# Scatter-adds with a relaxed wait, placed ahead of the gathers in GpSimd's order

**Profiler page.** The page is one execution under the profiler, slowest core; times in us unless marked ns, Lnnn a source line. Parts: engine busy times, 40 slices in busy tenths (PEclk is TensorE's granted clock), DMA queues, the critical chain, the costliest instruction groups (busy, mean ns, idle before and its releaser), DMA issues. The chain is left out here.

```text
span 2271.8 us, 39741 instructions
## 1 busy us (share of the span) xinstructions
PE 1866.2 (82%) x9913; PEld 1339.7 (59%) x9916; DVE 1291.0 (57%) x2823; ACT 550.6 (24%) x1031; POOL 1331.0 (59%) x1226
## 2 busy tenths in 40 slices
PE   1770688888999999999998699999796878888786
PEld 1660455555555555656565577777563467777675
DVE  3798444444455555555555799999666334334343
ACT  0654111111111111111111233322132234334342
POOL 0212677777777777777774577765400166556555
PEclk9999999999999999999999899999896699899998
DMA  4405777777777777777775466653332177877776
GB/s 151 139 6 194 233 238 235 230 234 231 236 237 235 232 230 234 236 233 233 231 237 176 140 221 222 220 169 111 115 131 98 41 159 147 170 158 136 172 134 105
DMA packets 163107, 413.96 MB, mean 182 GB/s; under 512 B 22797, under 2 KB 26894, under 8 KB 161018
## 3 DMA queue, kind: packets, MB, share of 16 engines
q0 software_dynamic: 86784, 262.32, 44.8%
q1 hardware_dynamic: 62862, 125.54, 16.2%
q10 hardware_dynamic: 13420, 25.65, 3.0%
HBM read 317.47 MB, written 95.95 MB: 182 GB/s over the span
## 5 line engine op out<-in xcount | busy, mean ns | idle before, releaser
L1546 POOL DMA_INDIRECT gathered<-gather_table,src_col x784 | 749.9, 956 | 288.4 <-issue 227.7
L1578 PE MATMUL ps_sum<-gathered,one_hot 128*128 128x512 f16 x1952 | 458.9, 382 | 83.3 <-DMA gathered<-gather_table,src_col 44.5
L1660 DVE TENSOR_SCALAR one_hot<-iota,tile_start,dst_col 128x128 bf16 x976 | 248.1, 342 | 244.0 <-issue 243.8
L1578 PEld LDWEIGHTS ps_sum<-gathered,one_hot 128*128 x1952 | 175.7, 98 | 325.2 <-issue 142.5
L1648 DVE TENSOR_TENSOR acc<-acc,ps_sum x245 | 168.3, 687 | 243.1 <-PE ps_sum L1578 241.0
L933 POOL DMA_INDIRECT rows<-token_rows,take_from x100 | 99.6, 996 | 215.9 <-POOLq L526 149.4
L944 POOL DMA_INDIRECT out<-y,add_to x96 | 155.3, 1618 | 104.7 <-DMA out<-y,add_to 68.2
L156 PE MATMUL ps_qv<-w_qkv_thi,xn_tlo 128*128 128x512 f32 x392 | 172.5, 440 | 0.0
L156 PE MATMUL ps_h<-x_thi,w_t 128*128 128x256 f32 x848 | 162.4, 285 | 1.4 <-DVE x_tlo L1041 1.4
L156 PE MATMUL ps_qv<-w_qkv_thi,xn_thi 128*128 128x512 f32 x392 | 153.8, 392 | 0.0
L156 PE MATMUL ps_qv<-w_qkv_tlo,xn_thi 128*128 128x512 f32 x392 | 153.5, 392 | 0.0
(11 more groups left out here) (319 smaller groups left out, 3741.1 us busy)
## 6 DMA issues: line engine op xcount, KB each, us to landing
w_parts<-w_two SPq DMA_DIRECT2D x32, 512.0 KB, 3.6
w_t<-w_parts SPq DMA_DIRECT2D x16, 1024.0 KB, 8.9
token_rows<-rows_d SPq DMA_DIRECT2D x7, 1799.0 KB, 7.5
gathered<-gather_table,src_col POOLq DMA_INDIRECT x784, 3.8
q_rows<-q ACTq DMA_DIRECT2D x49, 256.0 KB, 3.8
proj_rows<-q_rows SPq DMA_DIRECT2D x49, 256.0 KB, 3.9
x_rows_b<-in_x SPq DMA_DIRECT2D x48, 256.0 KB, 3.9
proj_t<-in_x SPq DMA_DIRECT2D x48, 256.0 KB, 3.7
```

The costliest lines, as they stand in the source:

```text
L1546: pool.indirect_dma_start(ring[:, g, e, :, :].rearrange("p a d -> p (a d)"), None, table, bass.IndirectOffsetOnAxis(src_col[:, at:at + 1], ...
L1578: last = pe.matmul(ps_sum[:, half, :], one_hot[:, half, e, :], ring[:, g, e, part, :], start=e == 0 and part == 0, stop=e == GE - 1 and pa ...
L1660: last = dve.tensor_scalar(one_hot[:, half, e, :], iota[:, :], start, dst_col[:, bass.ds(at * GE + e, 1)], ALU.add, ALU.is_equal)
```

**Timings so far.**

| what | value |
|---|---|
| time, median of 3 runs | 2272.48 us (2272.34 to 2272.9) |
| time of the profiled execution | 2273.55 us |
| its span | 2271.8 us |
| mean granted TensorE clock | 0.956 |
| PE busy | 1866.2 us (82%) |
| GpSimd busy | 1331.0 us (59%) |
| `ps_x_e` turning, PE, x432 | 73.8 us, idle before 79.3 us, most of it for DMA `rows` |
| gathers into `rows`, L933, x100 | 99.6 us, 996 ns each |
| scatter-adds into `out`, L944, x96 | 155.3 us, 1618 ns each, idle before 104.7 us |
| `ps_x_e` turning of a pair, in the chain | 1.31 us (x8) |
| granted clock, 1928 to 1934 and 1934 to 1940 us | 0.73 and 0.70 |

**Computes.**

```python
xn = layernorm(x)
logits = xn @ Wg                                  # [6250, 8]
top_logits, top_idx = top_k(logits, 2)
cw = sum(one_hot(top_idx, 8) * softmax(top_logits)[..., None], axis=-2)
for e in range(8):
    h = silu(xn @ W1[e]) @ W2[e]                  # 512 -> 256 -> 512
    out = out + cw[:, e:e+1] * h
x = x + out
```

**Patch.** The routing stage computes a table `landed_before`: for a pair that is the first or second of an expert, 16 times its number, for all others 16 times one less. The scatter-adds of pair g (for g from 2 to 47) wait until `added` has this value, instead of 16 g: within an expert they wait for the pairs up to g-2, at an expert's head for those up to g-1. And in GpSimd's order the scatter-adds of pair g stand ahead of the gathers of pair g+2, where they stood behind them.

```diff
@@ route
+                by_pair = pair_no[:, :].rearrange("p (g a) -> p g a", a=1).broadcast_to([1, PAIRS, NEXP])
+                step(dve.tensor_tensor(since[:, :, :], by_pair, starts[0:1, :].rearrange(
+                    "p (a e) -> p a e", a=1).broadcast_to([1, PAIRS, NEXP]), ALU.subtract))
+                step(dve.tensor_scalar(at_head[:, :, :], since[:, :, :], 0.0, None, ALU.is_equal))
+                step(dve.scalar_tensor_tensor(at_head[:, :, :], since[:, :, :], 1.0, at_head[:, :, :],
+                                              ALU.is_equal, ALU.max))
+                step(dve.tensor_reduce(heads[:, :], at_head[:, :, :], AX_X, ALU.max))
+                step(dve.tensor_tensor(enough[:, :], pair_no[:, :], heads[:, :], ALU.add))
+                step(dve.tensor_scalar(landed_before[:, :], enough[:, :], 1.0, 16.0, ALU.subtract, ALU.mult))
@@ experts, GpSimd
                 def add(g, index, half):
+                    enough = 16 * g
+                    if isinstance(g, int) and g > 1:
+                        enough = pool.value_load(landed_before[0:1, g:g + 1], min_val=16, max_val=16 * PAIRS)
                     for n in (0, 1):
                         pool.wait_ge(y_set[n], g + 2)
                         if n == 0 and (not isinstance(g, int) or g > 0):
                             for m in (0, 1):
-                                pool.wait_ge(added[m], 16 * g)
+                                pool.wait_ge(added[m], enough)
@@
                 for g in range(SURE):
+                    add(g, add_to[:, 2 * g:2 * g + 2], g % 2)
                     take(g + 2, take_from[:, 2 * g + 4:2 * g + 6])
-                    add(g, add_to[:, 2 * g:2 * g + 2], g % 2)
```

More of the change, by code:

```diff
@@ L451, in route @@
     bounds = keep("bounds", [1, NEXP + 1], I32)
+    landed_before = keep("landed_before", [1, PAIRS], I32)
     w1_t = [keep(f"w1_t{b}", [P, 2, C, FF], F32R) for b in (0, 1)]
@@ L495, in route @@
         token_no = sb("token_no", [P, 2], F32)
+        pair_no = sb("pair_no", [1, PAIRS], F32)
         unreal = sb("unreal", [P, 1], F32)
@@ L508, in route @@
             acc[:, 26 + n // 4, n % 4 * TILES:(n % 4 + 1) * TILES] for n in range(8))
+        since, at_head = (acc[0:1, t, 0:PAIRS * NEXP].rearrange("p (g e) -> p g e", e=NEXP) for t in (28, 29))
+        heads, enough = acc[0:1, 30, 0:PAIRS], acc[0:1, 31, 0:PAIRS]
         ps_x = [ps(f"ps_x{b}", [P, 512]) for b in range(3)]
@@ L551, in _ @@
                           allow_small_or_imprecise_dtypes=True).then_inc(const_set, 1)
+                pool.iota(pair_no[:, :], [[1, PAIRS]], base=0, channel_multiplier=0,
+                          allow_small_or_imprecise_dtypes=True).then_inc(const_set, 1)
                 pool.iota(row_one[:, :], [[0, 1]], base=1, channel_multiplier=1,
@@ L561, in _ @@
                 pool.memset(is_second[:, TILES:SLOTS], 0.0).then_inc(const_set, 1)
-                pool.wait_ge(const_set, 12)
+                pool.wait_ge(const_set, 13)
                 pool.affine_select(out=before_b[:, :], in_=ones_b[:, :], compare_op=ALU.is_gt, fill=0.0,
@@ L577, in _ @@
                 pe.wait_ge(gate_loaded, 16)
-                pe.wait_ge(const_set, 14)
+                pe.wait_ge(const_set, 15)
                 def start(t, n):
@@ L697, in _ @@
                 dve.wait_ge(root_set, 1)
-                dve.wait_ge(const_set, 14)
+                dve.wait_ge(const_set, 15)
                 def normalise(k, n):
@@ L877, in _, with experts @@
                 step(dve.tensor_scalar(take_from[:, 0:TILES], found, 1.0, None, ALU.subtract))
-    return take_from, add_to, is_second, bounds, w1_t, w2_t, w_loaded
-def experts(nc, sb_in, ps_in, sem, turns, settle, ident, token_rows, take_from, add_to, is_second, bounds, w1_t,
-            w2_t, w_loaded, w1_parts, w2_parts, out):
+    return take_from, add_to, is_second, bounds, landed_before, w1_t, w2_t, w_loaded
+def experts(nc, sb_in, ps_in, sem, turns, settle, ident, token_rows, take_from, add_to, is_second, bounds,
+            landed_before, w1_t, w2_t, w_loaded, w1_parts, w2_parts, out):
     scope = ExitStack()
```

**Estimate beforehand.** A ring of down projection, copy, scatter-adds, gather and turning was taken to bound each pair: 13.5 us for 8.0, +258 us over 47 pairs less some 10, about 2520, plus 70 for the clock: 2590 us, range 2505 to 2685.

**Effect.** The kernel now needs 14.1% more time.

| what | before | after |
|---|---|---|
| time, median | 2272.69 us (2272.34 to 2274.29) | 2593.3 us (2591.92 to 2594.96) |
| ratio | | 1.1409, 95% interval 1.139 to 1.1429 |
| span of the profiled execution | 2271.8 us | 2592.0 us |
| first gather of the expert stage | 1792.6 us | 1792.4 us |
| first scatter-add | 1810.03 us | 1808.68 us |

The time before is that of the runs on the same chip as those of the kernel after. The two traces agree up to the expert stage, the table `landed_before` included. All but 6.3 us of the 320.2 us by which the span grew arise in the 47 steps whose order was changed: 719.1 - 405.1 = 314.0 us.

The account below looks back on a forecast made before the run.

Parts of the forecast that it names:

- The direction and its cause: Whole kernel: slower by over 0.2%, chance 0.96, because gathers of g+2 now stand behind g's scatter-adds.
- The ring at full clock: Expert stage, per pair: copy, scatter-add, gather, turning and next down projection sum to 13.5 us, 5.5 more than 8.0.
- The clock: Expert stage: TensorE idles some 6 us a pair; slower down projection and turning add 1.5 us a pair, +70 us.
- The 10 us to be saved at weight loads: Expert stage: weight loads now overlap a wait that exists anyway, taking some 10 us off the +258 us.
- The other side, gathers that still land in time: Expert stage: gathers land before TensorE asks; its 7.0 us bounds pair, 2225 us; chance of faster by over 0.2% 0.03.

**Why the prediction was right, and which terms were off.**

**The direction and its cause: right.** The kernel went from 2272.69 to 2593.3 us, and the main cause is the order of GpSimd's instructions. TensorE turns the rows of pair g+2 ahead of the down projection of pair g+1. With the scatter-adds of pair g ahead of the gathers of g+2, those gathers can't be issued until the down projection of g is finished and copied out; before, they overlapped it. A ring closes: copy of `y`, two scatter-adds, gather, turning, down projection, copy of `y`. A pair went from 8.62 to 15.30 us in the mean, over 47 steps 314 us of the 320 us. With the relaxed wait kept and only the order put back, the kernel took 2240.86 us; with the order kept and the wait made strict again, 2596.26 us. So the order makes the whole loss, and the relaxed wait, worth 32 us in the old order, shows no gain in the new one, as there the scatter-adds, which land in 5.0 us, aren't asked for until some 13 us after they were issued. With the order kept, the wait strict and one of the two scatter-adds moved behind the gathers, the pair shrank by 2.18 us and the kernel from 2596.26 us by 108.6 us.

**The ring at full clock, forecast as 13.5 us: right in sum.** With filler matmuls that kept TensorE's clock up in most pairs, the median pair took 13.5 us. Two terms were off in opposite ways. The first gather was put at 3.9 us after the end of the down projection; in one pair of the changed kernel the projection ended at 1989.96 us and the gather was issued at 1994.46, 4.5 us later. The prediction let the second scatter-add follow VectorE's copy of the second tile, about 1.5 us after the projection's end. But the path runs through ScalarE's copy of the first tile and two scatter-adds issued back to back, and the second was issued 2.45 us after that end. The other way, 1.95 us were put between the landing of the first tile and the end of turning: 1.3 us until the second tile lands, and 0.65 for turning it. The second tile landed only 0.7 us after the first, while the first was being turned, and the eight transposes ran without a break, in 1.97 us at the low clock and 1.26 at the high one.

**The clock, forecast as 1.5 us a pair: right.** TensorE idles while the gather lands; in a pair read window by window the granted clock went 1.00, 0.63, 0.52, 1.00, and over 380 us of the stage its mean fell from 0.94 to 0.75. At 1.2 GHz turning took 1.97 us and at full clock 1.26, and the half of the down projection that is in the ring, with the start of the copy, 2.43 and 1.75 us: together 1.4 us. Median pair 15.1 us against 13.5 us with TensorE kept busy: 1.6 us. In nearly every stretch of 4 us in which a turning begins, from 1960 to 2160 us, the granted clock was 0.50 to 0.54. The Trainium skill, page "TensorE: Matmul & The Clock Gate", section "HAM oscillation — how this bites in real kernels", describes such a loop: the matmuls of a turn are shorter than the wait for the next data, and every turn starts at the low clock again. This case's trace agrees on the low clock at the start of a turn, but here it comes with more matmul work than wait: in one pair TensorE worked for 8.3 us, from 1984.52 to 1992.80 us, and then waited 7.2 us.

**The 10 us to be saved at weight loads: right in size, not borne out in its reason.** It was said that the loads would overlap a wait that exists anyway. The six steps at which an expert's weights change were about 3.6 us longer than the others before (11.8 against 8.2 us) and about 2 us after (17.1 against 15.0), so some 9 us were saved. But in the run with TensorE kept busy, where most other pairs ran at full clock, these steps were 3.7 us longer again (17.4 against 13.7). And the loads still delay the gather: at one such step of the changed kernel it landed 7.13 us after its issue, where the median of all gathers is 4.5. So what becomes smaller in the changed kernel seems to be the difference to ordinary pairs, which now pay for the clock as well. That is argued and not shown: the clock also fell at these steps in the run with TensorE kept busy, so what the overlap saves by itself was not separated.

**The other side, gathers that still land in time, with 2225 us:** it did not come. TensorE's wait for gathered rows in the expert stage grew from 65.2 to 312.1 us. The old order with the relaxed wait is the kernel in which the gathers come nearer to being in time, with 39.3 us of this wait; it took 2240.86 us.

**What to carry to other kernels.**

A queue that is worked in program order ties what it issues: before moving one transfer ahead of another, follow what the moved one waits for and ask whether the transfer now behind it feeds that same thing one turn later. Such a ring is summed link by link, and a wait that was worth removing (32 us here) can be lost many times over (352 us between the two orders) by where the instruction stands. If the ring leaves TensorE idle, add its links at the low clock.

**What the runs showed of the hardware.**

- Matmuls that compute nothing needed made the kernel faster, by 43 us, as they lifted the mean granted clock of the stretch from 0.75 to 0.97.
- Two gathers issued 1.32 us apart (1994.46 and 1995.78 us) landed 5.5 and 4.9 us later, 0.7 us apart, and the turning of the first tile hid the lateness of the second.
- With the DMA engines far less busy (share 0.76 before, 0.43 after, over 380 us) the gathers landed no sooner: 4.4 us in the median before, 4.5 us after.
